# A new order of the same steps on five engines, and a wait moved to its new first reader

## The edit

The numbers in `PLACED` are replaced, so that the steps stand in another order on each engine; the steps and what they compute stay. The low part of the normalized rows is now waited for in the first gate and in the first up tile of a batch, where before only the first gate tile waited, since in batch 3 two up tiles now come ahead of the gate. The diff, cut to the entries spoken of:

```diff
-    ("split_up", 2): dict(A=12.18, G=17), ("split_up", 0): dict(A=7.4, G=9.35), ("split_up", 3): dict(A=13.5, G=19.4),
-    ("split_up", 1): dict(A=8.5, G=9.8), ("step", 1): dict(T=8.22), ("gate_in", 1): dict(A=2.05),
-    ("x_dbl", 1): dict(T=7.7, A=2.75), ("bc", 1): dict(S=18.85), ("softplus", 1): dict(A=4.25, V=6.35, G=6.15),
...
-    ("finish", 0, 1): dict(V=17.6), ("residual", 0): dict(T=17, V=18.6, G=18.45, A=15.35), ("norm", 0): dict(V=19.7, A=18.6),
...
-    ("down", 0, 1, 1): dict(T=39.75), ("gate", 1, 0): dict(T=40, A=41.65), ("gate", 1, 1): dict(T=42.35, A=42),
...
-    ("up", 3, 1): dict(T=143.6, V=149.05), ("gate", 3, 0): dict(T=128.65, A=143.5), ("gate", 3, 1): dict(T=142.55, A=147.15),
-    ("up", 3, 0): dict(T=133.63, V=137.77),
-    ("conv", 1, 0): dict(T=1.2), ("conv", 1, 1): dict(T=3.37), ("conv", 1, 2): dict(T=3.4), ("conv", 1, 3): dict(T=5.75),
-    ("spread", 0, 1): dict(T=7.9), ("spread_delta", 0, 1): dict(T=5), ("sums", 0): dict(T=6.42), ("sums", 17): dict(T=34.42),
...
+    ("split_up", 2): dict(A=10, G=17.55), ("split_up", 0): dict(A=5.05, G=8.45), ("split_up", 3): dict(A=12.05, G=18.5),
+    ("split_up", 1): dict(A=9.6, G=15.1), ("step", 1): dict(T=2.22), ("gate_in", 1): dict(A=2.2),
+    ("x_dbl", 1): dict(T=1.75, A=2.4), ("bc", 1): dict(S=21.75), ("softplus", 1): dict(A=3.45, V=6.7, G=5.4),
...
+    ("finish", 0, 1): dict(V=16.9), ("residual", 0): dict(T=16.45, V=18.7, G=17.5, A=15.87), ("norm", 0): dict(V=20.35, A=20.05),
...
+    ("down", 0, 1, 1): dict(T=42.4), ("gate", 1, 0): dict(T=43.12, A=39.9), ("gate", 1, 1): dict(T=44.2, A=40.15),
...
+    ("up", 3, 1): dict(T=172.85, V=147.65), ("gate", 3, 0): dict(T=179.65, A=113.65), ("gate", 3, 1): dict(T=183.9, A=143.7),
+    ("up", 3, 0): dict(T=166.65, V=144.77),
+    ("conv", 1, 0): dict(T=0.2), ("conv", 1, 1): dict(T=0.42), ("conv", 1, 2): dict(T=0.45), ("conv", 1, 3): dict(T=0.72),
+    ("spread", 0, 1): dict(T=1.76), ("spread_delta", 0, 1): dict(T=0.45), ("sums", 0): dict(T=1.45), ("sums", 17): dict(T=45.47),
...
-                            if i == 0 and w == 0 and m == 0 and t == 2 * KB:
+                            if i == 0 and m == 0 and t == 2 * KB:
                                 pe.wait_ge(xnt_lo_ready, b + 1)
```

More of the change, by code:

```diff
@@ L54 @@
 PLACED = {
-    ("split_up", 2): dict(A=12.18, G=17), ("split_up", 0): dict(A=7.4, G=9.35), ("split_up", 3): dict(A=13.5, G=19.4),
-    ("split_up", 1): dict(A=8.5, G=9.8), ("step", 1): dict(T=8.22), ("gate_in", 1): dict(A=2.05),
-    ("x_dbl", 1): dict(T=7.7, A=2.75), ("bc", 1): dict(S=18.85), ("softplus", 1): dict(A=4.25, V=6.35, G=6.15),
-    ("delta", 1): dict(G=6.65), ("conv", 2, 0): dict(T=8.43), ("conv", 2, 1): dict(T=9.25), ("conv", 2, 2): dict(T=9.9),
-    ("conv", 2, 3): dict(T=10.22), ("gate_in", 2): dict(A=14.07), ("x_dbl", 2): dict(T=16.82, A=15.15),
@@ L65 @@
[L65 to L89, removed]
@@ L90 @@
-    ("wins", 2, 1, 0): dict(T=104.6, V=96.3), ("wins", 2, 1, 1): dict(T=105.65, V=99.7),
-    ("up", 3, 1): dict(T=143.6, V=149.05), ("gate", 3, 0): dict(T=128.65, A=143.5), ("gate", 3, 1): dict(T=142.55, A=147.15),
-    ("compare", 3, 0): dict(A=150.9, V=155.35), ("up", 3, 0): dict(T=133.63, V=137.77), ("down", 2, 0, 1): dict(T=114.95),
-    ("down", 2, 1, 1): dict(T=127.55), ("gate", 3, 2): dict(A=250.5, T=147.89), ("gate", 3, 3): dict(T=168.3, A=267.65),
-    ("wins", 3, 0, 0): dict(V=187.95, T=171.44), ("compare", 3, 1): dict(A=287.6, V=204.5),
@@ new lines @@
+    ("split_up", 1): dict(A=9.6, G=15.1), ("step", 1): dict(T=2.22), ("gate_in", 1): dict(A=2.2),
+    ("x_dbl", 1): dict(T=1.75, A=2.4), ("bc", 1): dict(S=21.75), ("softplus", 1): dict(A=3.45, V=6.7, G=5.4),
+    ("delta", 1): dict(G=5.85), ("conv", 2, 0): dict(T=5.07), ("conv", 2, 1): dict(T=7.07), ("conv", 2, 2): dict(T=7.25),
+    ("conv", 2, 3): dict(T=7.95), ("gate_in", 2): dict(A=14.1), ("x_dbl", 2): dict(T=14.68, A=15.15), ("bc", 2): dict(S=35.4),
+    ("step", 2): dict(T=20.65), ("softplus", 2): dict(A=21.8, V=26.3, G=24.1), ("delta", 2): dict(G=24.2),
@@ new lines @@
+    ("conv", 3, 0): dict(T=11.5), ("conv", 3, 1): dict(T=12.15), ("conv", 3, 2): dict(T=12.18), ("conv", 3, 3): dict(T=13.54),
+    ("x_dbl", 3): dict(T=17.5, A=17.9), ("bc", 3): dict(S=91.6), ("step", 3): dict(T=30),
+    ("softplus", 3): dict(A=33.25, V=38.3, G=35.35), ("delta", 3): dict(G=38.35), ("finish", 0, 0): dict(V=12.1),
+    ("finish", 0, 1): dict(V=16.9), ("residual", 0): dict(T=16.45, V=18.7, G=17.5, A=15.87),
+    ("norm", 0): dict(V=20.35, A=20.05), ("normed", 0): dict(T=20.6, A=21.35, V=22.2), ("gate", 0, 1): dict(T=22.62, A=22.5),
@@ new lines @@
+    ("up", 0, 0): dict(T=23.52, V=28.9), ("gate", 0, 2): dict(T=22.7, A=26), ("gate", 0, 0): dict(T=22.55, A=22.05),
+    ("gate", 0, 3): dict(T=22.72, A=26.55), ("silu", 0): dict(A=26.65), ("up", 0, 1): dict(T=24.9, V=29.2),
+    ("up", 0, 3): dict(T=28.2, V=30.85), ("wins", 0, 0, 0): dict(T=30.75, V=34.15), ("up", 0, 2): dict(T=25.6, V=29.85),
+    ("wins", 0, 1, 1): dict(T=35.37, V=36.95), ("compare", 0, 0): dict(A=27.55, G=29.4),
+    ("wins", 0, 0, 1): dict(T=31.75, V=34.35), ("compare", 0, 1): dict(A=32.95, G=32.5), ("down", 0, 0, 0): dict(T=36),
@@ new lines @@
+    ("down", 0, 0, 1): dict(T=36.15), ("result", 0, None): dict(V=40.95, S=130.45), ("down", 0, 1, 0): dict(T=38.3),
+    ("wins", 0, 1, 0): dict(T=33.7, V=36.2), ("down", 0, 1, 1): dict(T=42.4), ("finish", 1, 0): dict(V=30.45),
+    ("norm", 1): dict(V=37.1, A=36.8), ("residual", 1): dict(T=33.15, V=35.65, G=33), ("finish", 1, 1): dict(V=34.8),
+    ("normed", 1): dict(T=36.42, A=38.05, V=39.3), ("gate", 1, 0): dict(T=43.12, A=39.9),
+    ("gate", 1, 1): dict(T=44.2, A=40.15), ("gate", 1, 2): dict(T=44.82, A=43.5), ("gate", 1, 3): dict(T=48.72, A=43.7),
@@ new lines @@
+    ("silu", 1): dict(A=45.05), ("compare", 1, 0): dict(A=45.75, G=48.85), ("up", 1, 1): dict(T=50.6, V=48.3),
+    ("up", 1, 0): dict(T=50.1, V=47.85), ("up", 1, 3): dict(T=54.9, V=49.7), ("wins", 1, 0, 1): dict(T=60.25, V=53),
+    ("wins", 1, 0, 0): dict(T=57.6, V=52.45), ("up", 1, 2): dict(T=54.62, V=48.45), ("compare", 1, 1): dict(A=49.55, G=49.85),
+    ("wins", 1, 1, 0): dict(T=63.57, V=53.1), ("down", 1, 0, 0): dict(T=70.62), ("down", 1, 0, 1): dict(T=72.3),
+    ("down", 1, 1, 0): dict(T=78.05), ("down", 1, 1, 1): dict(T=85.45), ("result", 1, None): dict(V=58.95, S=179.4),
@@ new lines @@
+    ("wins", 1, 1, 1): dict(T=64.1, V=53.25), ("finish", 2, 0): dict(V=46.5), ("finish", 2, 1): dict(V=51.8),
+    ("residual", 2): dict(T=61.25, V=53.05, G=51.8), ("norm", 2): dict(V=53.6, A=53.7),
+    ("normed", 2): dict(T=76.25, A=53.85, V=58.7), ("gate", 2, 0): dict(T=86.65, A=58.05),
+    ("gate", 2, 1): dict(T=89.85, A=59.3), ("gate", 2, 2): dict(T=90.12, A=70.35), ("gate", 2, 3): dict(T=91.22, A=71.55),
+    ("up", 2, 0): dict(T=93.25, V=78.2), ("up", 2, 1): dict(T=94.2, V=82.85), ("up", 2, 2): dict(T=100.07, V=84.9),
@@ new lines @@
+    ("silu", 2): dict(A=78.3), ("up", 2, 3): dict(T=101.47, V=93.55), ("compare", 2, 0): dict(A=85.95, V=85.25),
+    ("finish", 3, 0): dict(V=61.96), ("finish", 3, 1): dict(V=107), ("wins", 2, 0, 0): dict(T=107.75, V=99.05),
+    ("wins", 2, 0, 1): dict(T=114.8, V=105.4), ("compare", 2, 1): dict(A=88.6, V=100.7),
+    ("residual", 3): dict(T=144.12, V=117.45, G=79.95), ("down", 2, 1, 0): dict(T=155.15),
+    ("norm", 3): dict(A=92.45, V=137.75), ("normed", 3): dict(T=155.9, A=108.5, V=141.05), ("down", 2, 0, 0): dict(T=148.7),
@@ new lines @@
+    ("wins", 2, 1, 0): dict(T=119.8, V=110.96), ("wins", 2, 1, 1): dict(T=133.92, V=113.45),
+    ("up", 3, 1): dict(T=172.85, V=147.65), ("gate", 3, 0): dict(T=179.65, A=113.65), ("gate", 3, 1): dict(T=183.9, A=143.7),
+    ("compare", 3, 0): dict(A=190.65, V=188.25), ("up", 3, 0): dict(T=166.65, V=144.77), ("down", 2, 0, 1): dict(T=149.48),
+    ("down", 2, 1, 1): dict(T=164.15), ("gate", 3, 2): dict(A=186.65, T=185.2), ("gate", 3, 3): dict(T=199.34, A=290.8),
+    ("wins", 3, 0, 0): dict(V=204.75, T=207.35), ("compare", 3, 1): dict(A=383.55, V=239.85),
@@ new lines @@
+    ("up", 3, 2): dict(T=185.77, V=193.4), ("up", 3, 3): dict(T=202.89, V=195.3), ("wins", 3, 0, 1): dict(T=208.5, V=212.3),
+    ("down", 3, 0, 0): dict(T=217.95), ("wins", 3, 1, 0): dict(V=241.4, T=224.2), ("down", 3, 1, 0): dict(T=218.4),
+    ("wins", 3, 1, 1): dict(T=252.45, V=263.1), ("result", 3, 0): dict(V=280.9, S=228.1), ("down", 3, 0, 1): dict(T=270.35),
+    ("down", 3, 1, 1): dict(T=295.7), ("result", 3, 1): dict(V=284.65, S=260.85), ("conv", 1, 0): dict(T=0.2),
+    ("conv", 1, 1): dict(T=0.42), ("conv", 1, 2): dict(T=0.45), ("conv", 1, 3): dict(T=0.72), ("spread", 0, 1): dict(T=1.76),
@@ new lines @@
+    ("spread", 1, 0): dict(A=11.33), ("spread", 1, 1): dict(A=20.5), ("spread", 2, 0): dict(A=28.55),
+    ("spread", 2, 1): dict(A=35.85), ("spread", 3, 0): dict(A=44.4), ("spread", 3, 1): dict(A=50.45),
```

(13 more changed lines are left out.)

## The computation

```python
# batch 4, length 256, ctx 128 wide, x 256 wide, 16 states, hidden 1024
z = layernorm(x)
xs = einsum('ed,bld->bel', in_proj_w, ctx)
u = silu(causal_conv(xs, conv_w, taps=4) + conv_b)
x_dbl = einsum('ke,bel->bkl', x_proj_w, u)          # 8 rows of steps, 16 of B, 16 of C
delta = softplus(dt_proj_w @ x_dbl[:, :8] + dt_proj_b)
state = state * exp(delta_t * A) + (delta_t * u_t) * B_t     # 256 steps of a scan
y = (sum over states of state * C_t + D * u) * silu(z)
x = x + tanh(g_xattn) * y
h = silu(layernorm(x) @ w_gate) * (layernorm(x) @ w_up)
h = h where it is one of the two largest by magnitude of its group of four, else 0
out = x + tanh(g_ffn) * (h @ w_down)
```

## Baseline

| | before |
|---|---|
| time, median of 3 runs | 206.41 us (206.12 to 211.79) |
| profiled execution | 206.56 us, span 204.8 us |
| TensorE matmul busy | 174.0 us (85%) |
| VectorE busy | 167.7 us (82%) |
| ScalarE busy | 135.6 us (66%) |
| GpSimd busy | 129.2 us (63%) |
| mean granted TensorE clock | 0.958 |

### Profiler output for the unedited kernel

The page is one execution under the profiler, slowest core; times in us unless marked ns, Lnnn a source line. Parts: engine busy times, 40 slices in busy tenths (PEclk is TensorE's granted clock), DMA queues, the critical chain, the costliest instruction groups (busy, mean ns, idle before and its releaser), DMA issues.

```text
span 204.8 us, 3376 instructions
## 1 busy us (share of the span) xinstructions
PE 174.0 (85%) x1134; PEld 132.5 (65%) x1134; DVE 167.7 (82%) x236; ACT 135.6 (66%) x264; POOL 129.2 (63%) x118
## 2 busy tenths in 40 slices
PE   7997663959885999687599999857999999999994
PEld 7754332635462796554258887544799876899983
DVE  0779885996969999999999999999999788333761
ACT  2869689768948989995496699967369920044200
POOL 5414994999789977999975986999672450100000
PEclk9999999797999589999789999999999999999999
DMA  6829990069949500455930253000001000010001
GB/s 158 242 61 235 319 368 4 1 149 229 201 125 218 118 3 0 102 109 128 219 69 0 48 140 72 0 3 0 0 3 51 3 0 3 0 51 2 3 0 51
DMA packets 9425, 17.86 MB, mean 87 GB/s; under 512 B 1456, under 2 KB 7360, under 8 KB 8640
## 3 DMA queue, kind: packets, MB, share of 16 engines
q1 hardware_dynamic: 9232, 17.61, 34.2%
q10 hardware_dynamic: 176, 0.04, 0.1%
HBM read 13.32 MB, written 1.18 MB: 71 GB/s over the span
## 4 chain that ended last, share of the span: by engine, by line
PE 39%; POOL 15%; issue 10%; DVE 9%; ACT 7%; DVEq 0%; POOLq 0%; ACTq 0%
PE work L1007 16%; PE work L1034 9%; POOL prod L474 7%; POOL leads L490 6%; PE y_ps L879 5%; DVE state L766 4%; PE decay L1034 3%; PE work L1021 3%; DVE drive L699 2%; ACT decay L517 2%; POOL up_lo L439 2%; PE y_ps L873 1%; PE du_ps L1007 1%; ACT up_raw L664 1%; ACT up_raw L654 1%
## 5 line engine op out<-in xcount | busy, mean ns | idle before, releaser
L474 POOL TENSOR_TENSOR prod<-state,bc_all 128x512 f32<-128x512 f32 x64 | 80.5, 1280 | 21.3 <-DVE state L766 10.9
L766 DVE TENSOR_TENSOR_SCAN state<-decay,drive 128x512 f32<-128x512 f32 x64 | 76.3, 1208 | 3.5 <-issue 1.6
L517 ACT ACTIVATE decay<-steps_d,a_neg 128x255 f32<-128x255 f32 x96 | 40.7, 463 | 2.4 <-DVE state L766 2.2
L879 PE MATMUL y_ps<-prod,gather 128*64 128x256 f32 x256 | 37.3, 412 | 4.6 <-POOL prod L474 4.3
L699 DVE TENSOR_TENSOR drive<-du_ps,bc_all 128x1024 f32<-128x1024 f32 (+1 forms) x33 | 38.7, 1173 | 1.8 <-DMA bc_all<-bc_rows_dram 1.0
L879 PEld LDWEIGHTS y_ps<-prod,gather 128*64 128x64 f32 x256 | 18.0, 145 | 18.4 <-POOL prod L474 8.5
L1007 PE MATMUL work<-xnt_hi,up_lo 128*128 128x256 f32 x120 | 26.3, 302 | 1.4 <-DVE h L820 0.7
L1007 PE MATMUL work<-xnt_hi,up_hi 128*128 128x256 f32 x120 | 24.8, 289 | 0.0
L1007 PE MATMUL work<-xnt_lo,up_hi 128*128 128x256 f32 x120 | 24.8, 289 | 0.0
L1007 PEld LDWEIGHTS work<-xnt_hi,up_lo 128*128 128x128 f32 x120 | 19.5, 200 | 5.8 <-issue 2.9
L1034 PE MATMUL work<-down_sb,h_kept 128*128 128x256 f32 x96 | 21.9, 381 | 0.0
(11 more groups left out here) (134 smaller groups left out, 263.5 us busy)
## 6 DMA issues: line engine op xcount, KB each, us to landing
bc_all<-bc_rows_dram SPq DMA_DIRECT2D x12, 512.0 KB, 7.4
steps_d<-steps_sb SPq DMA_DIRECT2D x24, 128.0 KB, 2.4
bc_all<-bc_rows_dram SPq DMA_DIRECT2D x6, 256.0 KB, 5.8
x_sb<-in_x_dram SPq DMA_DIRECT2D x4, 256.0 KB, 5.7
up_raw<-in_w_gate_dram SPq DMA_DIRECT2D x1, 1024.0 KB, 7.6
up_raw<-in_w_up_dram SPq DMA_DIRECT2D x1, 1024.0 KB, 9.7
down_sb<-in_w_down_dram SPq DMA_DIRECT2D x1, 1024.0 KB, 11.7
out_dram<-x_sb SPq DMA_DIRECT2D x3, 256.0 KB, 2.2
```

Of the source, the lines that this page charges most:

```text
L474: pool.tensor_tensor(prod[:, n % N_PROD], state[:, n % N_STATE], bc_all[:, b % 2, 1, step[2] % NH][:, None].broadcast_to([P, 2, L]), ALU.m ...
L517: last = act.activation(decay[n % N_DECAY][:, r, 1:L], steps[:, 1:L], ACT.Exp, scale=a_neg[:, 2 * c + r, np:np + 1])
L766: dve.tensor_tensor_scan(state[:, n % N_STATE].rearrange("p a t -> p (a t)"), decay[n % N_DECAY][:].rearrange("p a t -> p (a t)"), drive[: ...
L879: last = pe.matmul(y_ps[HALF * r:HALF * r + HALF, c], gather[:], prod[:, n % N_PROD, r], start=False, stop=(np == NH - 1), tile_position=( ...
```

## Timing with the edit

Slower: a run takes 2.2% more time than it did.

| | before | after |
|---|---|---|
| median of the runs | 206.94 us (206.12 to 211.79) | 211.21 us (210.79 to 211.72) |
| ratio to before, 95% interval | | 1.0221 [1.0169, 1.0273] |
| profiled execution | 206.56 us, span 204.8 us | 211.72 us, span 209.9 us |
| mean granted clock of that execution | 0.958 | 0.935 |

The new order is slower by 2.2%, some 4.6 us, where 203.5 us was forecast. The four executions of the new kernel whose clock is known had 0.935, 0.942, 0.951 and 0.951 at spans of 209.9, 209.0, 209.5 and 209.3 us. From 0.942 to 0.951 the span did not get shorter.

A forecast was written before the change was run, and what follows sets the result against it. VectorE sets the pace up to about 156 us, then TensorE runs almost without a gap. 206.4 - 3.0 (half of 6.0 us of waits) + 1.0 (sums 17) - 0.9 (clock and tail) = 203.5 us, range 200.5 to 207.

The forecast's parts named there:

- half of VectorE's longest waits between 18 and 68 us: VectorE's four longest idle places there, 6.0 us together; the new order was to remove half, 3.0 us.
- one new wait: TensorE's sums 17, now behind batch 0's down projection and three gate tiles of batch 1, may hand 1 us back.
- clock and tail: Lowered clock at 67 to 71 us and the stretch from 156 us on: about 0.9 us gained together.
- 1.7 us for x_sb: VectorE's wait for ScalarE's copy into x_sb; taking batch 0's finish and residual one unit earlier eats into it.
- 1.3 us for a GpSimd product: VectorE's wait; moving one split_up from behind unit 9 to behind unit 15 frees GpSimd ahead of it.
- The wait for sp_exp: VectorE's 1.4 us wait; batch 1's softplus one unit earlier on ScalarE should take most of it.
- the 1.6 us before a scan: One of VectorE's four longest waits between 18 and 68 us, counted in the 6.0 us.
- Sums 17 behind batch 0's down projection, 1 us back: On TensorE these sums also stand behind three gate tiles of batch 1, which may hand 1 us back.
- The tail, "0 to 0.5 us", only shuffled: From 156 us on, 48 us of TensorE work at full clock, only reordered: 0 to 0.5 us.
- The moved wait of the code itself: The moved wait for xnt_lo costs nothing, since the gate needs xnt_lo too.
- the dip at 67 to 71 us: Lowered clock while VectorE is busy anyway; repairing it gives at most 2.1 us, little of it reaching the end.
- The strongest way to slower: TensorE idle just before the last stretch, lowered clock there: about 209 us; slower by over 2% had chance 0.08.

## Review

### Why the prediction was wrong

The forecast was 203.5 us: 206.4, less 3.0 us for half of VectorE's longest waits between 18 and 68 us, plus 1.0 us for one new wait, less 0.9 us for clock and tail. Measured were 211.21 us, a ratio of 1.0221.

- **What set the end.** The step that failed is the one that let the 3.0 us of removed waits go straight to the end, and had no term for what the new positions do behind them. TensorE runs from batch 1's down projection to the end almost without a gap, so the time changes only if this last stretch starts at another time or gets shorter or longer. It got worse in both: it starts at 146.70 instead of 144.24 us, and from there to VectorE's last addition it lasts 60.5 instead of 57.8 us. This is the main cause of the loss. It comes mostly from the new order of the middle part (batch 1's and most of batch 2's feed-forward steps) and of the last one (batch 2's down projection, batch 3's feed-forward steps): with these two new and all ahead of them old, the kernel took 210.7 us against 207.44 us, ratio 1.0167, of the whole change's 1.0221. One profiled execution of each kernel gives (us; the length is from the start of the down projection to the start of the last addition):

| order | first scan | down projection of batch 1 starts | length from there |
|---|---|---|---|
| before | 15.84 | 144.24 | 57.8 |
| last part new | 15.87 | 144.51 | 59.2 |
| middle part new | 16.39 | 145.61 | 59.1 |
| middle and last new | 16.46 | 145.83 | 60.5 |
| all new | 16.53 | 146.70 | 60.5 |
| all new, batch 2's addition behind xnt_lo | 16.60 | 146.72 | 59.2 |

- **The length.** The last part adds 1.4 us and the middle part 1.3 us, together the 2.7 us. Of the first, 1.05 us is a wait of TensorE for xnt_lo. Of the second, some 1.0 us is the sums of units 52 and 53, 8 matmuls that now stand behind the down projection. The few tenths left in each are not explained.
- **The start.** The down projection needs VectorE's last products of batch 1, which end at 146.64 instead of 143.72 us, so up to there VectorE's lateness does count. Counted from the first scan, the stretch starts 1.8 us later: 1.0 us of it is there with middle and last part new, and 0.8 us comes with the first part (all ahead of these two). By the times the first part is worth 0.5 us (medians) or 0.54% (ratios), within the uncertainty.
- **The waits to be removed.** Two went as forecast: VectorE's 1.7 us for x_sb and 1.3 us for a GpSimd product. The wait for sp_exp, which was to go, did not, 1.7 us after 1.4, the 1.6 us before a scan stayed, and the wait for bc_all's DMA grew from 1.0 to 2.2 us. The scan of unit 48 comes 3.5 us late (0.7 of them from the first scan on) instead of 2 us early. The sum listed what the new positions remove and only one new wait of 1 us; here the new order made more waits for VectorE than it took away.
- **Sums 17 behind batch 0's down projection, 1 us back.** No run isolated it, and no wait of VectorE is seen that belongs to it. The waits of that stage, 0.7 and 0.6 us for batch 0's comparison tiles and 0.35 us for batch 1's mixed, need only what stands ahead of these sums on TensorE.
- **The middle part.** It was not in the sum at all. Alone it costs 2.4 us (ratio 1.0117 [1.0083, 1.0151]). Batch 2's residual tile behind batch 1's first comparisons costs 1.2 us when moved alone in the kernel before (1.0056 [1.0032, 1.008]), and the sums of units 52 and 53 behind the down projection nothing that is clear (1.0013 [0.9984, 1.0042]), though they lengthen the last stretch by 1.0 us. In the new kernel, though, putting the residual group back did not help (1.0211, together with the later addition of batch 2's result). So the place is known, and which of its steps carry the loss stays open; their costs depend on each other.
- **The tail, "0 to 0.5 us", only shuffled.** It costs 1.3 us alone (ratio 1.0065 [1.0042, 1.0089]). VectorE adds batch 2's result ahead of writing xnt_lo, and that addition needs a down projection that TensorE does behind the normed tile. TensorE then waits 1.05 us for xnt_lo at 185 us. With the addition behind xnt_lo the last stretch is 59.2 instead of 60.5 us. The step that failed read TensorE's order alone and not VectorE's. The moved wait of the code itself, at the first up tile, is only where this shows: xnt_lo was late.
- **The lowered clock.** The forecast booked 0.9 us of gain for it with the tail, but the mean clock was not raised, 0.935 to 0.951 against 0.958. Whether the dip at 67 to 71 us reaches the end was not tried. The strongest way to slower named a gap of TensorE with the lowered clock behind it, at about 209 us. The gap came (4.3 us at 134 us, then 0.50 from 138 to 142 us), but it did not cost the time. With 36 matmuls of zeros in the gap the clock was 1.00 there and the kernel took 211.65 us, no less than the new kernel's 211.21 us. TensorE then waited 1.06 us for h_kept and 0.84 us for x_sb, and began the down projection only 0.15 us earlier. So the slower outcome came, but not by the way that the forecast had given for it.

The Trainium skill, "TensorE: Matmul & The Clock Gate", section "HAM oscillation — how this bites in real kernels", describes this pattern: an idle gap of TensorE, then work at half clock that costs extra time in every such round. The trace agrees that the gap is followed by a granted clock of 0.50 (the 1.2 GHz level). But here the extra time was not lost to the kernel: it fell in front of work that needed VectorE, and giving the clock back gained nothing (211.65 us with the filled gap).

### What to carry to other kernels

Before counting a removed wait, find the engine that runs without a gap to the end, find whose work lets this stretch start, and ask of each moved step one question: does the stretch start earlier, or does it hold less work or fewer holes? A reordering changes every engine's queue, so read all of them at the same place; a hole of 1.05 us here came from the order of two steps on VectorE, not on TensorE. When a low clock stands beside a loss, fill the gap ahead of it with useless matmuls: if the clock comes back and the time does not fall, the clock only went along. And a step's cost measured alone in one order need not hold in another.

### What was not expected of the hardware and the order

The loss of the parts was nearly additive for middle and last (1.17% and 0.65% alone, 1.67% together), but not for the first: with the old middle behind it, it was 2.98%, more than all three together. There ScalarE idled 5.36 us for a drive of VectorE, ahead of work that batch 1's comparisons need; that order of two ScalarE steps is in neither of the two full tables. The kernel with a mean clock of 0.959 (211.66 us, gap filled) was as slow as the same order at 0.935 (211.72 us).
